# Another order of pieces in slot 1 and in the last two attention-side slots of a two-layer transformer kernel

## The diff under test

Only the table of pieces changes, in three of its entries. No instruction is added or taken away.

- Slot 1 (prepare of sequence 1, and the weights). Key, value and query projections move from halves 0 to 8 to halves 8 to 14, the query's split into high and low parts from half 8 to half 25, w_split from half 11 to half 4, and w_turn from half 26 to half 29.
- Slot 16 (2 * BATCH). It issues the seven experts of its own sequence up to half 16 and ends them at half 25 instead of 30, and issues the first two expert pieces of the next sequence ("x+") at halves 27 and 30.
- Slot 17. It has five expert pieces of its own instead of seven; three of them stand ahead of or between the output transposes (f_out01, f_out23). The pieces of slot 18 ("x+" here) follow as before.

```diff
 SPECIAL = {
-    1: {0: "a_stats a_norm a_turn a_latent a_rope_k", 2: "a_key", 3: "a_split_k", 4: "a_value", 6: "a_query",
-        8: "a_split_q", 9: "a_norms", 10: "a_peak", 11: "w_split", 12: "a_flag", 23: "a_shift", 24: "w_ternary",
-        26: "w_turn"},
+    1: {0: "a_stats", 1: "a_norm a_turn", 4: "w_split", 8: "a_latent a_rope_k a_key", 9: "a_split_k a_value",
+        14: "a_query", 24: "w_ternary", 25: "a_split_q", 27: "a_norms", 29: "w_turn a_peak",
+        31: "a_flag a_shift"},
...
-    2 * BATCH: {0: "f_out01", 1: "f_out23", 3: "f_turn f_rms", 5: "x", 8: "f_project", 10: "x", 12: "f_stats",
-        15: "f_norm", 17: "x", 19: "f_split", 21: "x", 22: "f_logits", 23: "f_scores f_choose0 x", 24: "x",
-        28: "f_choose1 f_choose2 x", 29: "f_gates", 30: "x_last"},
-    2 * BATCH + 1: {0: "f_out01", 1: "f_out23 f_turn f_rms", 2: "f_project", 3: "x", 4: "x", 5: "x", 6: "x x", 7: "x",
-        8: "f_stats f_norm", 9: "x", 10: "f_split f_logits f_scores f_choose0 f_choose1 f_choose2 x_last",
-        11: "x+", 12: "x+", 13: "x+", 14: "x+ x+ x+", 15: "x+ x_last+"},
+    2 * BATCH: {0: "f_out01", 2: "f_out23 x", 3: "f_turn", 4: "f_rms", 5: "f_project", 7: "x", 8: "x x x", 10: "x",
+        13: "f_stats", 16: "f_norm x", 17: "f_split", 19: "f_logits f_scores f_choose0", 24: "f_choose1",
+        25: "f_choose2 x_last", 27: "f_gates x+", 30: "x+"},
+    2 * BATCH + 1: {0: "x", 1: "f_out01 x x", 2: "f_out23", 3: "f_turn f_rms", 4: "f_project", 5: "x", 6: "f_stats f_norm",
+        7: "x", 8: "f_split f_logits f_scores f_choose0 f_choose1", 9: "f_choose2 x_last", 10: "x+", 11: "x+ x+",
+        12: "x+ x+ x+", 13: "x+ x_last+"},
     2 * BATCH + 2: {}}
```

## The program it belongs to

```python
# layer 0 attention: latent projections, rope on interleaved pairs, 16 heads of width 8, no mask
ct_q  = x @ Wd_q_w + Wd_q_b
query = heads(ct_q @ Wu_q_w + Wu_q_b) + heads(_rope(ct_q @ Wq_r_w + Wq_r_b, cos, sin))
ct_kv = x @ Wd_kv_w + Wd_kv_b
key   = heads(ct_kv @ Wu_k_w + Wu_k_b) + heads(_rope(x @ Wk_r_w + Wk_r_b, cos, sin))
value = heads(ct_kv @ Wu_v_w + Wu_v_b)
out   = softmax(query @ key.T / scale) @ value;  out @ Wo_w + Wo_b
# layer 0 experts: 8 routed, top 2, and 2 shared; layer 1: 6 routed, top 2, and 1 shared
for e in range(N_EXPERTS):
    h = silu(xt @ w1[e].T) * (xt @ w3[e].T)
    y = y + gate_e[:, None] * (h @ w2[e].T)
# layer 1 attention: weights rounded to three levels per group of 64, 16 query heads on 4 key
# heads, rms norm of q and k, rope, causal softmax, rms norm, projection with rounded weights
```

## Baseline

| | before |
|---|---|
| median of 3 runs | 1013.39 us (1009.68 to 1017.11) |
| profiled execution | 1009.84 us, span 1007.8 us |
| TensorE busy | 867.0 us (86%), 6643 matmuls |
| VectorE busy | 689.8 us (68%) |
| ScalarE busy | 569.1 us (56%), of it 419.9 us in 512 exponentials |
| GpSimd busy | 156.3 us (16%) |
| mean granted TensorE clock | 0.973 of full |

### Its profile

The page is one execution under the profiler, slowest core; times in us unless marked ns, Lnnn a source line. Parts: engine busy times, 40 slices in busy tenths (PEclk is TensorE's granted clock), DMA queues, the critical chain, the costliest instruction groups (busy, mean ns, idle before and its releaser), DMA issues. The chain is left out here.

```text
span 1007.8 us, 18138 instructions
## 1 busy us (share of the span) xinstructions
PE 867.0 (86%) x6643; PEld 422.8 (42%) x6651; DVE 689.8 (68%) x2066; ACT 569.1 (56%) x833; POOL 156.3 (16%) x132
## 2 busy tenths in 40 slices
PE   6578789999899999998888988898998888899775
PEld 2112224434334343344434545444454545454443
DVE  5483566676766757666758676787878696966676
ACT  2386675675756757664666454455656555556311
POOL 1000002213012030122101303021212111111130
PEclk9688999999999999999999999999999999999988
DMA  6220131121411214112050222204040504040200
GB/s 242 80 72 1 31 138 48 49 84 48 133 47 38 95 49 131 48 38 95 1 179 1 86 95 85 74 18 142 13 147 1 158 1 150 10 120 28 75 5 19
DMA packets 51735, 72.36 MB, mean 72 GB/s; under 512 B 3284, under 2 KB 49148, under 8 KB 49340
## 3 DMA queue, kind: packets, MB, share of 16 engines
q1 hardware_dynamic: 51356, 69.71, 21.6%
q10 hardware_dynamic: 288, 1.45, 0.4%
HBM read 53.90 MB, written 17.26 MB: 71 GB/s over the span
## 5 line engine op out<-in xcount | busy, mean ns | idle before, releaser
L481 ACT ACTIVATE prob<-ps 128x1024 f32<-128x1024 f32 (+3 forms) x512 | 419.9, 863 | 218.0 <-PE ps L1074 116.4
L1089 PE MATMUL ps<-prob,vals 128*32 128x512 f32 (+3 forms) x2048 | 238.6, 535 | 7.3 <-ACT prob L481 4.3
L890 DVE SCALAR_TENSOR_TENSOR work<-work,ps 128x512 f32<-128x512 f32 x136 | 93.4, 687 | 88.0 <-ACT work L536 87.4
L1233 PEld LDWEIGHTS ps<-down,work 128*128 128x128 f32 x1088 | 140.7, 194 | 17.4 <-issue 1.3
L536 ACT ACTIVATE work<-ps 128x512 f32<-128x512 f32 x136 | 81.1, 596 | 114.1 <-PE ps L1212 112.9
L1233 PE MATMUL ps<-down,work 128*128 128x128 f32 x1088 | 143.8, 278 | 0.1
L1068 PE MATMUL ps<-q_st,k_st 32*128 32x512 f16 (+3 forms) x1024 | 118.2, 350 | 25.6 <-ACT prob L481 15.8
L1210 PE MATMUL ps<-f_hi,up_hi 128*128 128x512 f16 x272 | 105.3, 387 | 25.1 <-DVE work L890 6.9
L449 POOL TENSOR_TENSOR work<-work 128x512 f32<-128x512 f32 x56 | 72.7, 1299 | 227.2 <-DVE work L896 227.2
L1211 PE MATMUL ps<-f_lo,up_hi 128*128 128x512 f16 x272 | 103.4, 380 | 0.0
L1212 PE MATMUL ps<-f_hi,up_lo 128*128 128x512 f16 x272 | 103.3, 380 | 0.0
(11 more groups left out here) (178 smaller groups left out, 922.6 us busy)
## 6 DMA issues: line engine op xcount, KB each, us to landing
k_st<-k_rows SPq DMA_DIRECT2D x16, 512.0 KB, 3.9
q_st<-q_rows SPq DMA_DIRECT2D x16, 512.0 KB, 3.8
work<-g_rows SPq DMA_DIRECT2D x4, 2048.0 KB, 7.7
gate_cols<-g_rows SPq DMA_DIRECT2D x4, 2048.0 KB, 7.7
work<-g_rows SPq DMA_DIRECT2D x4, 1536.0 KB, 6.6
gate_cols<-g_rows SPq DMA_DIRECT2D x3, 1536.0 KB, 6.5
k_rows<-khi SPq DMA_DIRECT2D x32, 128.0 KB, 2.4
q_rows<-qhi SPq DMA_DIRECT2D x32, 128.0 KB, 3.1
```

What stands on the lines that cost most here:

```text
L481: A(prob[:, j % 3, 2 * half:2 * half + 2, q0:SEQ], ps[:, 2 * half:2 * half + 2, q0:SEQ], ACT.Exp, scale=SCORE_SCALE[layer]).then_inc(sems[ ...
L890: V.scalar_tensor_tensor(u[:, k % 2, :], th[:, k % 2, :], 1.0, ps[:, AB, :], ALU.add, ALU.mult).then_inc(a_read, 1)
L1089: last = mm(ps[32 * hh:32 * hh + 32, OB, q0:SEQ], vh, prob[:, j % 3, hh, q0:SEQ], start=kb == 0, stop=kb == NT - 1)
L1233: done = mm(ps[:, LAST_BANKS[k] if whole else YB, b * P:(b + 1) * P], v[:, k % 4, b * P:(b + 1) * P], down[:, n * P:(n + 1) * P], start=wh ...
```

## Timing with the edit

New time over old: 0.9949, so faster.

| | before | after |
|---|---|---|
| median | 1012.49 us (20 runs, 1009.28 to 1017.2) | 1007.05 us (20 runs, 1004.55 to 1011.74) |
| ratio | | 0.9949, 95% interval 0.9935 to 0.9962 |
| profiled execution's span | 1007.8 us | 1007.4 us |
| TensorE busy | 867.0 us | 866.0 us |
| mean granted TensorE clock | 0.973 | 0.975 |

The kernel is 5.4 us faster by the medians (the interval says 3.8 to 6.6 us). The two profiled executions differ by 0.4 us only. They have to be compared by stretches, because code that the change doesn't touch takes another time in them: slot 1 begins at 33.57 us before and at 36.48 us after.

The account below looks back on a forecast made before the run. With no work added or removed, the prediction took TensorE's waiting in order to stretch slot 1, and a nearly always busy TensorE to limit slot 16. Its sum was 1013.4 - 4 - 1 = 1008.4 us, range 1000 to 1018.

Parts of the forecast that it names:

- Putting the projections off gains some 6 us at the start: Start of slot 1: round 1 follows round 0 at about 36 us, its exponentials having started at 42.82; some 6 us gained.
- The projections then cost about 5.5 us in halves 8 and 9: Slot 1, halves 8 and 9: the moved projections cost about 5.5 us there, instead of similar stalls over rounds 1 to 6.
- By rounds alone slot 1 would end near 75 us: End of slot 1: counting only rounds, it ends near 75 us, where slot 2's first scores came at 85.15 before.
- w_turn, the transposes of the rounded weights, hardly waiting: Near slot 1's end: placed at half 29, w_turn hardly waits; ScalarE idled 3.89 us for the transposed ternary weights before.
- Slot 2 then waits for its queries until about 80 us: Slot 1 to 2: the query's low part follows w_ternary on VectorE, ready at about 71; slot 2 starts near 80.
- 9.3 us from slot 0: Slot 0's delay from the low part's end at 24.29 to the scores, 9.3 us, used to place slot 2's start.
- The 1 us taken off for a slow clock after that wait: Slot 1's gain of 5 us is cut by 1 us for a cold clock after the wait for slot 2's queries.
- the gain of 4 us: Slot 1 as a whole: 5 us gained, less 1 us for a cold clock, 4 in all.
- Two more expert pieces cost slot 16 about 3.5 us: Slot 16, TensorE busy 9.69 of 10 us: two more expert pieces, spaced 2.23 us in slot 17, cost some 3.5 us.
- The tail gives back 4.5 us: Slot 17 loses two expert pieces; pieces between output transposes fill some TensorE idle time against their own waits: 4.5 us gained.
- 4 + 1 = 5 us was forecast: Whole kernel: 4 us gained in slot 1 and net 1 us in slots 16 and 17.

## Review

### Why the prediction was right, and where its sum was not

**The main cause.** The gain comes mostly from slot 1, where the projections of the next sequence no longer stand ahead of the second round and the split of its query comes late. With the new slot 1 alone the kernel took 1008.12 us against 1013.7 (ratio 0.9939, interval 0.9917 to 0.9960), 6.2 us less. Half of that came with the new start alone, with the projections at halves 8 to 14 and w_split at half 4: 1010.75 us (0.9969, 0.9951 to 0.9987); what w_split's earlier place alone is worth wasn't tested. With the new slots 16 and 17 alone it took 1011.42 us (0.9980, 0.9963 to 0.9996), 2.0 us less. In the traces slot 1, from its first scores to slot 2's, takes 51.0 to 52.4 us in the three with the old order of its start, 49.90 us with the new start alone, and 48.83 and 48.32 us with the whole new order. Slots 16 and 17 with what follows go from 106.94 to 105.58 us.

**Putting the projections off gains some 6 us at the start: right.** Round 1's exponentials started 9.3 us after the slot's first scores before (33.57 to 42.82) and 2.9 us after them afterwards (36.48 to 39.42), 6.3 us sooner. Two things make that up. TensorE works through its instructions in order, so the scores of round 1 stood behind the projections and their waits for ScalarE and VectorE. And the projections ran at a bad moment: TensorE had been idle for 7 us, and its granted clock was 0.50, which is the 1.2 GHz level. Two projection matmuls took 2.08 us there and 1.13 us at half 8, with the clock at 1.00 (2.4 GHz). Now rounds run in that slow stretch: the eight value matmuls of a round take 1.94 us instead of 1.07, but ScalarE needs 1.94 us for its two exponentials anyway. A round there takes 2.41 us (39.65 to 42.06), so rounds hide most of what the slow clock costs, and projections could not. The Trainium skill, "TensorE: Matmul & The Clock Gate", Part 1, puts it so: "the default state is throttled, and activity releases the throttle". The trace agrees: 0.50 after the idle time, and 1.00 from about 42 us before and 43 us after, once TensorE had worked for some microseconds.

**The projections then cost about 5.5 us in halves 8 and 9: right.** ScalarE idled 4.86 us for the key and 1.19 us before the next exponentials. Before, between 43 and 60 us, it idled 1.44, 0.36, 0.69 and 2.40 us, 4.9 in all, over the first rounds.

**What the prediction left out: a slow stretch in the middle of the slot.** Before, TensorE waited 1.36 and 0.92 us for the query's square and its norm at halves 8 to 10, ScalarE idled the 2.40 us behind that, and the clock was at 0.50 from 56 to 62 us. That stretch stands in the three traces with the old start (mean clock 0.80, 0.80 and 0.91 from 50 or 51 us to the ternary work) and in none with the new one (1.00 each time). Over the whole slot the mean clock was 0.78 to 0.81 with the old start and 0.86 to 0.88 with the new. That these waits made the clock fall isn't shown: with the new start alone TensorE waited 1.57 us for the same square, and the clock stayed at 1.00.

**By rounds alone slot 1 would end near 75 us, with w_turn, the transposes of the rounded weights, hardly waiting: this step failed.** That meant a slot of 41.4 us; it took 48.83 and 48.32. The rounding itself (the ternary work) started 28.4 us after the slot's first scores, 2 us later than forecast, and from there to slot 2's scores it was 20.5 us, where 15 were forecast. w_turn indeed stopped waiting, but the wait didn't go away: VectorE's ternary work runs 9.4 us in one block, from 64.84 to 74.21 us, and the third copy of heads stands behind it in VectorE's order, at 74.13. The value matmuls of the next group need that copy and the exponentials, so TensorE stood 1.77 us, until 74.95. The profile puts this wait down to the exponential, and the copy and the exponential ended together, near 74.8 us: on ScalarE the query's high part and its square, which now come at half 25, held the exponential until 73.82. The clock then was at 0.50 from 74 to near 81 us, which made two rounds' value matmuls 1.9 us long instead of 1.07, and ScalarE idled 2.75 us. Its last idle time, 1.90 us, follows w_turn (0.74 us) and a wait of 0.58 us of the piece beside it for the copy of w_turn's result. With w_turn moved alone in the old kernel the copy of heads alone was the limit: TensorE waited 2.66 us for it, ScalarE idled 3.81 us, where it had been 3.89, and the kernel took 1012.2 us against 1013.7 (0.9982, 0.9964 to 1.0000).

**Slot 2 then waits for its queries until about 80 us: this step failed too.** The low part of the query did come late, at 74.73 us, behind the ternary work, as forecast. But it reached q_st sooner than forecast: the copy into q_st was issued at 77.69 us, and such a copy takes 3.8 us in the page's median, so by this estimate it landed near 81.5 us; slot 2's scores started at 85.31, 3.8 us later, behind the values of the rounds. The forecast had taken 9.3 us from slot 0, where the issue of q_st came 5.3 us after the low part ended (24.29 to 29.62), in part behind the issues of the next x and of the query's high part; in slot 1 the high part had been sent before, and the issue came 2.3 us after. The 1 us taken off for a slow clock after that wait had no row behind it, and the wait didn't happen: slot 2's scores ran at 1.00. The slow clock came earlier, from 74 us on.

The slot was forecast at 46.4 us, or 47.4 with the slow clock, and measured at 48.3 to 48.8. That is luck in part: a wait that didn't happen stood in for rounds that took longer. Against the one trace of the kernel before, the gain of 4 us should have been 2.8 to 3.3; by the runs it was 6.2 (4.1 to 8.4).

**Two more expert pieces cost slot 16 about 3.5 us: right.** It grew from 44.44 to 48.04 us, 3.60 us for two pieces that are spaced 2.23 us in slot 17. Over the slot TensorE was busy 42.08 us before and 45.84 after, 3.76 us more, and its idle time went only from 2.36 to 2.20 us.

**The tail gives back 4.5 us: right in size.** What follows slot 16 shrank from 62.50 to 57.54 us, 4.96. Nearly all is the two pieces that left, 4.46 us. The pieces between the output transposes fill little: from the last copy of heads to the end of the residual add it is 15.84 us with three pieces in it, 9.15 without their 3 x 2.23 us, against 9.39 before. So the change moves two pieces from a stretch in which TensorE is busy 40.43 of 62.50 us, where a piece costs 2.23 us, into one in which it is busy 42.08 of 44.44, where a piece cost 1.8 us, about its own TensorE work (3.76 us for two). Only the difference, 1.4 us in this pair of traces (2.0 us by the runs, 0.4 to 3.7), is won.

**The sum.** 4 + 1 = 5 us was forecast, and 5.4 measured (3.8 to 6.6). The pair of traces accounts for 2.8 us in slot 1 (3.3 with the trace of the new slot 1 alone) and 1.4 us in slots 16 and 17, 4.1 to 4.6 in all. By the runs the two parts gain 6.2 and 2.0 us, together more than the whole change, but their intervals are wide enough to cover that. Most of the gap between traces and runs goes with the clock. The kernel before was profiled in an execution of 1009.84 us at a mean clock of 0.973, where the medians of its executions were 1012.49 and 1013.7 us, and the mean clock of the 31 had a median of 0.968. Among these 31 the longer executions have the lower clock: 1008.66 us at 0.972, 1017.77 us at 0.962, and over all of them some 0.75 us for each 0.001. The new slot 1 alone had a median of 0.976, the whole change 0.975, the new slots 16 and 17 alone 0.969. So the one trace of the kernel before understates what the old slot 1 usually costs. Where in the kernel its other executions lose the clock isn't shown; in the trace with only w_turn moved (1017.55 us, 0.963) it stayed at 0.50 until 13.5 us into slot 1 instead of 8.5, and the slot took 52.42 us.

### What to carry to other kernels

Where the clock is low, put first the work whose partner engine needs about as long anyway: here rounds whose two exponentials take as long as their value matmuls at half clock hid most of the slow stretch, and projections did not. When comparing two orders, look at the clock of each stretch as well as at the waits: here one order had a slow stretch in the middle that the other didn't. Moving the piece that is seen to wait gains little if something else in the same order stands behind the same long block; look at what the block's own engine has next, and who needs that. When pieces move from a stretch where TensorE often waits into one where it is nearly always busy, expect only the difference between what a piece costs in either, not its whole length. And compare the mean granted clock of many executions before taking one trace as the typical one.

### What the runs showed of the hardware that had not been expected

The same instructions in slot 0 took two different times, and the clock goes with it. Busy time in stretches, before and then after (the row's last figures are the granted clock, the DMA share and GB/s):

```profile
14.00:16.00 2.00, 2.00 (x6) 0.76 (x8) 0.75 (x1) 0.00 (x0) 0.00 (x0) 1.00 1.09 241
16.00:18.00 2.00, 2.00 (x15) 1.38 (x16) 1.64 (x3) 0.00 (x0) 0.00 (x0) 1.00 0.90 374
```

```profile
14.00:16.00 2.00, 1.71 (x2) 0.84 (x3) 0.00 (x0) 0.23 (x1) 0.00 (x0) 0.50 1.10 302
16.00:18.00 2.00, 2.00 (x4) 0.34 (x2) 0.75 (x1) 0.00 (x0) 0.00 (x0) 0.50 0.81 335
```

In the second execution the 24 warm-up matmuls were done sooner, and TensorE idled before the first transposes; then the clock was at the 1.2 GHz level through the first projections, and slot 1 began 2.9 us later:

```profile
2.30 8.20 PE L1242 MATMUL ps<-pads 128*128 128x512 f16 x24 [2.30 <-POOL pads L454]
10.65 0.63 PE L1109 MATMUL ps<-first,a_xn 128*128 128x128 f32 x4
```

```profile
2.30 7.00 PE L1242 MATMUL ps<-pads 128*128 128x512 f16 x24 [2.30 <-POOL pads L454]
10.56 0.63 PE L1109 MATMUL ps<-first,a_xn 128*128 128x128 f32 x4 [1.26 <-DVE a_xn L631]
```

The six traces split three to three between 33.6 and 36.5 us, in kernels whose slot 0 is the same. In the three early ones the warm-up matmuls took 8.1 to 8.3 us with at most 0.21 us of idle time behind them, and the clock stayed at 1.00 until 20 us; in the three late ones they took 7.0 to 7.2 us with 1.2 to 1.3 us of idle time behind them, and the clock was at 0.50 by 14 us. Slot 2's two lengths go with the clock too: from 110 to 145 us its mean was 0.90 in all three traces with 52.3 us and 0.85 in all three with 53.3 us. So do slots 8 to 15: before and after have no stretch below 1.00 there, and the four others have one to three stretches of ten microseconds with a mean near 0.83. What starts these falls isn't shown.

Two profiled executions can therefore differ by 3 to 4 us up to slot 3, and by up to 2.8 us in slots 8 to 15, in code that the change doesn't touch. That is as much as this change is worth, so the comparison has to be made stretch by stretch, and the size of the gain taken from many runs. The Trainium skill, "TensorE: Matmul & The Clock Gate", Part 1, says that how many matmuls run cold at the start varies between runs of one kernel. The traces, one of each kernel, fit that, with 2.9 us between the two cases here.
